# Attention: the maximum's scores in two 64-row halves, with row buffers of their own

## The edit

The maximum's scores get buffers of their own, `q_max` and `k_max`: each head is four products of parts (64 rows instead of 96), two heads stand above each other in 128 partitions, and the two matmuls of a unit use rows 0 to 63 and 64 to 127. The causal part, one 128-column matmul per head before, becomes two of 64 columns with 64 rows per head. The second pass keeps its 96 + 3 rows, with two buffers instead of three, loaded one turn ahead instead of two. The ones in k_rows are set by GpSimd instead of VectorE, the maximum's rows are loaded first, and ORDER is another string.

```diff
-    NBUF = 3
+    NBUF = 2
+    NVROWS = 3
...
+        q_max = [sb(f"q_max{i}", [P, 2, S], BF16) for i in range(NBUF)]
+        k_max = [sb(f"k_max{i}", [P, 2, S], BF16) for i in range(NBUF)]
...
-        ORDER = ("sssvmsmsmssmssmssvsssmvvmssmssmsvsmssmsvmss"
-                 "msvsmsmssmsmsvsmsmmsssvssmsmsvssmsmsvvmsssm")
+        ORDER = ("sssmsvmmsssmsmsssvsssmvvsssmmssmvsssmmsvssm"
+                 "msssvssmmssmsmvmsssmmvsssmmsvsssmmssvvmsssm")
...
+        def load_max_rows(eng, which, G):
+
+            buf = G % NBUF
+            head, tok = (G % 8) * (GH * HD), (G // 8) * S
+            rows, parts = {"q": (q_max, (0, 0, 1, 1)), "k": (k_max, (0, 1, 0, 1))}[which]
+            for s in range(2):
+                for r, part in enumerate(parts):
+                    src = g.scratch[which][part, head + s * 2 * HD:head + (s + 1) * 2 * HD, tok:tok + S]
+                    a = s * HALF_ROWS + r * HD
+                    eng.dma_start(rows[buf][a:a + HD, :, :], src.rearrange("(h r) t -> r h t", h=2)).then_inc(max_rows_loaded[buf], 16)
...
             def turn(G, buf, cycle):
                 if G + 2 < GROUPS:
+                    sp.wait_ge(neg_ready, G + 1)
+                    load_max_rows(sp, "q", G + 2)
+                    load_max_rows(sp, "k", G + 2)
+                if G + 1 < GROUPS:
                     at_least(sp, scored, G * NK)
-                    load(G + 2, (buf + 2) % NBUF)
+                    load_rows(sp, "q", G + 1, (buf + 1) % NBUF)
+                    load_rows(sp, "k", G + 1, (buf + 1) % NBUF)
                 if not is_last(G):
                     sp.wait_ge(ring_done, turned(G))
-                    load_max(after(buf, cycle)[0])
-
+                    load_neg((buf + 1) % NBUF)
+
+            load_max_rows(sp, "q", 0)
             load_rows(sp, "q", 0, 0)
+            sp.dma_start(wo[:], g.wo_in).then_inc(wo_loaded, 16)
+            load_max_rows(sp, "q", 1)
+            load_max_rows(sp, "k", 1)
             sp.wait_ge(rows_loaded[0], LOADS)
-            sp.dma_start(wo[:], g.wo_in).then_inc(wo_loaded, 16)
-            sp.wait_ge(ones_ready, NBUF)
-            load(1, 1)
...
                 for s in range(2):
-                    h = s * 2 + hp
-                    last = nc.tensor.matmul(bank[:, s, 0:w], q_rows[buf][0:ROWS, h, i * P:(i + 1) * P],
-                                            k_rows[buf][0:ROWS, h, half * D:half * D + w], start=True, stop=not diagonal)
-                    if diagonal:
-                        last = nc.tensor.matmul(bank[:, s, w - P:w], triangle[:, 0, :], ident_b[:], start=False, stop=True)
+                    r = slice(s * HALF_ROWS, (s + 1) * HALF_ROWS)
+                    last = nc.tensor.matmul(bank[:, s, 0:w], q_max[buf][r, hp, i * P:(i + 1) * P],
+                                            k_max[buf][r, hp, half * D:half * D + w], start=True, stop=not diagonal)
+                if diagonal:
+                    for part in range(2):
+                        for s in range(2):
+                            r = slice(s * HALF_ROWS, (s + 1) * HALF_ROWS)
+                            a = w - P + part * HALF_ROWS
+                            last = nc.tensor.matmul(bank[:, s, a:a + HALF_ROWS], triangle[r, part, :], ident_b[r, r], start=False, stop=part == 1)
                 last.then_inc(ring_ready, 1)
...
             pe.wait_ge(ready, 1)
-            pe.wait_ge(rows_loaded[0], LOADS)
+            pe.wait_ge(max_rows_loaded[0], MAX_LOADS)
...
-            act.wait_ge(ones_ready, 1)
+            load_max_rows(act, "k", 0)
             load_rows(act, "k", 0, 0)
...
-            for i in range(NBUF):
-                nc.vector.memset(k_rows[i][ROWS:ROWS + 3, :, :], 1.0).then_inc(ones_ready, 1)
```

More of the change, by code:

```diff
@@ L895, in attention @@
         k_rows = [sb(f"k_rows{i}", [P, GH, S], BF16) for i in range(NBUF)]
-        v_rows = [sb(f"v_rows{i}", [P, QT, GH, 32]) for i in range(NBUF)]
+        q_max = [sb(f"q_max{i}", [P, 2, S], BF16) for i in range(NBUF)]
+        k_max = [sb(f"k_max{i}", [P, 2, S], BF16) for i in range(NBUF)]
+        v_rows = [sb(f"v_rows{i}", [P, QT, GH, 32]) for i in range(NVROWS)]
         probs = [sb(f"probs{i}", [P, GH, D]) for i in range(NPROB)]
@@ L906, in attention @@
         ident_b = sb("ident_b", [P, P], BF16)
-        triangle = sb("triangle", [P, 2, P], BF16)
+        triangle = sb("triangle", [P, 3, P], BF16)
         scores = [ctx.enter_context(nc.psum_tensor(f"att_scores{i}", [P, D], F32)) for i in range(NSCORE)]
@@ L913, in attention @@
         rows_loaded = [sem(f"rows_loaded{i}") for i in range(NBUF)]
+        max_rows_loaded = [sem(f"max_rows_loaded{i}") for i in range(NBUF)]
         max_loaded = [sem(f"max_loaded{i}") for i in range(NBUF)]
@@ L934, in attention @@
         LOADS = 12 * 16
+        MAX_LOADS = 16 * 16
+        HALF_ROWS = P // 2
         def queries(half, j):
@@ L1030, in _, with load_neg @@
         def _(sp):
[L1031 to L1035, removed]
+            def load_neg(buf):
                 sp.dma_start(q_rows[buf][ROWS:ROWS + 3, :, :].rearrange("c h (i t) -> c (h i) t", t=P), neg_turned[:]).then_inc(max_loaded[buf], 16)
@@ L1040, in turn @@
                 if G + 2 < GROUPS:
+                    sp.wait_ge(neg_ready, G + 1)
+                    load_max_rows(sp, "q", G + 2)
+                    load_max_rows(sp, "k", G + 2)
+                if G + 1 < GROUPS:
                     at_least(sp, scored, G * NK)
-                    load(G + 2, (buf + 2) % NBUF)
+                    load_rows(sp, "q", G + 1, (buf + 1) % NBUF)
+                    load_rows(sp, "k", G + 1, (buf + 1) % NBUF)
                 if not is_last(G):
                     sp.wait_ge(ring_done, turned(G))
-                    load_max(after(buf, cycle)[0])
+                    load_neg((buf + 1) % NBUF)
+            load_max_rows(sp, "q", 0)
             load_rows(sp, "q", 0, 0)
+            sp.dma_start(wo[:], g.wo_in).then_inc(wo_loaded, 16)
+            load_max_rows(sp, "q", 1)
+            load_max_rows(sp, "k", 1)
             sp.wait_ge(rows_loaded[0], LOADS)
-            sp.dma_start(wo[:], g.wo_in).then_inc(wo_loaded, 16)
-            sp.wait_ge(ones_ready, NBUF)
-            load(1, 1)
             sp.wait_ge(ring_done, NU + 1)
-            load_max(0)
+            load_neg(0)
             turns(turn)
-            sp.wait_ge(max_loaded[(GROUPS - 1) % NBUF], 16 * (GROUPS // NBUF + 1))
+            sp.wait_ge(max_loaded[(GROUPS - 1) % NBUF], 16 * (GROUPS // NBUF))
         @block.tensor
@@ L1098, in score, with value @@
                 if diagonal:
-                    last = nc.tensor.matmul(bank[:, 0:P], triangle[:, 1, :], ident_b[:], start=False, stop=True)
+                    last = nc.tensor.matmul(bank[:, 0:P], triangle[:, 2, :], ident_b[:], start=False, stop=True)
                 last.then_inc(scored, 1)
-            def value(G, buf, t):
+            def value(G, t):
                 half, j = STEPS[t]
@@ L1112, in value @@
                     last = nc.tensor.matmul(o_bank[32 * h:32 * h + 32, a - half * D:z - half * D],
-                                            v_rows[buf][:, j, h, :], probs[t % NPROB][:, h, 0:z - a],
+                                            v_rows[G % NVROWS][:, j, h, :], probs[t % NPROB][:, h, 0:z - a],
                                             start=(j == 0), stop=(j == (QT // 2 - 1 if half == 0 else QT - 1)),
@@ L1119, in turn @@
                 base = ring_base(G)
+                pe.wait_ge(rows_loaded[buf], (cycle + 1) * LOADS)
                 pe.wait_ge(max_loaded[buf], cycle * 16 + 16)
@@ L1126, in turn @@
                         if t == NT - 1:
-                            value(G - 1, (buf + NBUF - 1) % NBUF, t)
+                            value(G - 1, t)
                         else:
-                            value(G, buf, t)
+                            value(G, t)
                     else:
@@ L1139, in turn @@
                             if unit[1] == UNITS[0]:
-                                pe.wait_ge(rows_loaded[(buf + k) % NBUF], (cycle + (buf + k) // NBUF) * LOADS + LOADS)
-                            max_unit(unit[1], base, n, bank, (buf + k) % NBUF)
+                                pe.wait_ge(max_rows_loaded[(G + k) % NBUF], ((G + k) // NBUF + 1) * MAX_LOADS)
+                            max_unit(unit[1], base, n, bank, (G + k) % NBUF)
             pe.wait_ge(ready, 1)
-            pe.wait_ge(rows_loaded[0], LOADS)
+            pe.wait_ge(max_rows_loaded[0], MAX_LOADS)
             for n, u in enumerate(UNITS):
@@ L1147, in _ @@
             turn_max(0, NU, ring[NU % NRING], 1)
-            pe.wait_ge(pool_ready, 2 * NBUF)
+            pe.wait_ge(pool_ready, 2 * NVROWS)
+            pe.wait_ge(ones_ready, NBUF)
             turns(turn)
-            value(GROUPS - 1, (GROUPS - 1) % NBUF, NT - 1)
+            value(GROUPS - 1, NT - 1)
             turn_o(ring_base(GROUPS - 1), 1, ring_bank(GROUPS - 1, 1), GROUPS - 1)
@@ L1186, in _ @@
         def _(pool):
```

(25 more changed lines are left out.)

## What the kernel has to compute

```python
q = (x @ wq).reshape(b, s, H, HD)
k = (x @ wk).reshape(b, s, H, HD)
v = (x @ wv).reshape(b, s, H, HD)
q = _apply_rotary(q, cos, sin)
k = _apply_rotary(k, cos, sin)
scale = 1.0 / jnp.sqrt(jnp.float32(HD))
scores = jnp.einsum('bqhd,bkhd->bhqk', q, k) * scale
causal = jnp.tril(jnp.ones((s, s), dtype=bool))
scores = jnp.where(causal[None, None], scores, jnp.finfo(scores.dtype).min)
probs = jax.nn.softmax(scores, axis=-1)
out = jnp.einsum('bhqk,bkhd->bqhd', probs, v).reshape(b, s, d)
return out @ wo
```

## Where the time went without the edit

| what | value |
|---|---|
| time, median of 3 (lowest, highest) | 1199.02 us (1198.98, 1200.05) |
| the profiled execution: its time, its span | 1200.04 us, 1198.3 us |
| TensorE busy, 700 to 800 us / share of the span | 97.57 us of 100 / 89% |
| VectorE busy, same | 73.75 us / 70% |
| ScalarE busy, same | 67.84 us / 42% |
| granted TensorE clock, 700 to 800 us | 1.00 |
| granted clock and DMA share, 520 to 560 us | 0.50, 0.71 |
| DMA share, 700 to 800 us | 0.34 |
| turns between 620 and 1000 us (12 splits of the maxima by GpSimd) | 12, 31.6 us each |

### One profiled run, no edit

How to read it: one execution, slowest core, us unless ns; L and a number is a source line. 1 busy time by engine, 2 the same in 40 slices (tenths; PEclk the granted TensorE clock), 3 DMA queues, 4 the chain that set the end, 5 groups by cost and what they waited for, 6 DMA issues and landing times. The chain is left out here.

```text
span 1198.3 us, 19825 instructions
## 1 busy us (share of the span) xinstructions
PE 1060.7 (89%) x6878; PEld 687.8 (57%) x6878; DVE 835.0 (70%) x1504; ACT 504.2 (42%) x1090; POOL 263.6 (22%) x413
## 2 busy tenths in 40 slices
PE   1788898888988999907799999999999999998998
PEld 1677676767777878802344444444444444436887
DVE  2788888889765667647577777777777777603575
ACT  1322213222112333300456666666676666672111
POOL 1232378323213656531000000000000000000021
PEclk9899999999998999955899999999999999998999
DMA  9400000000000323354333323233344443000012
GB/s 274 157 0 0 1 1 0 1 0 1 1 5 31 104 82 88 96 105 88 54 55 46 54 42 51 48 47 46 50 55 55 55 54 55 1 1 1 0 52 90
DMA packets 46008, 58.28 MB, mean 49 GB/s; under 512 B 12136, under 2 KB 24808, under 8 KB 45936
## 3 DMA queue, kind: packets, MB, share of 16 engines
q1 hardware_dynamic: 39360, 55.27, 22.9%
q10 hardware_dynamic: 6576, 2.06, 1.1%
HBM read 40.13 MB, written 16.78 MB: 47 GB/s over the span
## 5 line engine op out<-in xcount | busy, mean ns | idle before, releaser
L1241 DVE TENSOR_REDUCE att_part_max<-att_ring 128x2 f32<-128x1024 f32 (+3 forms) x384 | 355.1, 956 | 121.0 <-PE att_ring L1067 74.2
L1170 ACT ACTIVATE att_probs<-att_scores 128x512 f32<-128x512 f32 (+3 forms) x768 | 330.4, 498 | 195.4 <-PE att_scores L1099 157.0
L1067 PE MATMUL att_ring<-att_k_rows,att_q_rows 96*128 96x512 bf16 (+3 forms) x768 | 212.6, 341 | 48.3 <-DVE att_ident_b L1233 30.3
L1096 PE MATMUL att_scores<-att_q_rows,att_k_rows 99*128 99x512 bf16 (+3 forms) x768 | 217.9, 330 | 6.3 <-DMA att_q_rows<-att_neg_turned 3.8
L1112 PE MATMUL att_o<-att_probs,att_v_rows 128*32 128x512 f32 (+3 forms) x1536 | 157.9, 498 | 0.9 <-ACT att_probs L1170 0.7
L1096 PEld LDWEIGHTS att_scores<-att_q_rows,att_k_rows 99*128 99x128 bf16 x768 | 74.9, 98 | 127.4 <-ACT att_probs L1170 78.3
L1067 PEld LDWEIGHTS att_ring<-att_k_rows,att_q_rows 96*128 96x128 bf16 x768 | 69.3, 100 | 128.2 <-DVE att_part_max L1241 52.0
L1070 PE MATMUL att_ring<-att_ident_b,att_triangle 128*128 128x128 bf16 x512 | 106.6, 227 | 0.0
L1202 POOL TENSOR_TENSOR att_neg_parts<-att_neg,att_one 128x32 bf16<-128x32 f32 x16 | 4.0, 251 | 465.0 <-DVE att_neg L1246 465.0
L1099 PE MATMUL att_scores<-att_ident_b,att_triangle 128*128 128x128 bf16 x512 | 102.4, 221 | 0.0
L371 PE MATMUL ffn_y_bank<-w_hi,ffn_xt_lo 128*128 128x512 f32 x192 | 80.0, 417 | 0.7 <-DVE x L547 0.4
(11 more groups left out here) (165 smaller groups left out, 1931.5 us busy)
## 6 DMA issues: line engine op xcount, KB each, us to landing
att_q_rows<-q_parts SPq DMA_DIRECT2D x96, 128.0 KB, 4.4
att_k_rows<-k_parts SPq DMA_DIRECT2D x90, 128.0 KB, 7.1
q_parts<-qkv_parts SPq DMA_DIRECT2D x48, 128.0 KB, 2.3
k_parts<-qkv_parts SPq DMA_DIRECT2D x48, 128.0 KB, 2.3
x<-in_L_attn_data SPq DMA_DIRECT2D x4, 1024.0 KB, 11.9
out<-x SPq DMA_DIRECT2D x16, 256.0 KB, 2.1
v_then_o<-in_L_ffn_W_base SPq DMA_DIRECT2D x1, 1024.0 KB, 6.3
mask_in<-in_L_attn_mask SPq DMA_DIRECT2D x1, 1024.0 KB, 9.6
```

Source lines behind the costliest of these rows:

```text
L1067: last = nc.tensor.matmul(bank[:, s, 0:w], q_rows[buf][0:ROWS, h, i * P:(i + 1) * P], k_rows[buf][0:ROWS, h, half * D:half * D + w], start ...
L1096: last = nc.tensor.matmul(bank[:, 0:z - a], k_rows[buf][0:ROWS + 3, h, j * P:(j + 1) * P], q_rows[buf][0:ROWS + 3, h, a:z], start=True, st ...
L1170: nc.scalar.activation(probs[t % NPROB][:, h, 0:z - a], scores[n % NSCORE][:, 0:z - a], ACT.Exp, scale=float(HD) ** -0.5).then_inc(exped, 1)
L1241: nc.vector.tensor_reduce(part_max[:, :, hp, i, half], bank[:, :, 0:w], AX.X, ALU.max).then_inc(ring_done, 1)
```

## A guess before measuring

TensorE's matmul queue was taken to bound the attention turns. From 1199 us: 34 less over 15 turns (net about 2.3 each), 6 back for VectorE waits, 5 less for the earlier start, about 1166 us, range 1146 to 1190.

## On the chip

Run time went down by 3.5%.

The changed kernel took 1157.64 us (1155.76 to 1158.55, 4 runs), the kernel before beside it 1199.53 us (1198.98 to 1200.50): a ratio of 0.9648, 95% interval 0.9631 to 0.9665, or 41.9 us less. The profiled execution of the changed kernel has a span of 1155.4 us against 1198.3 us.

A forecast was written before the change was run, and what follows sets the result against it.

The forecast's parts named there:

- That TensorE bounds the turns: In the attention turns TensorE's matmul queue is the limit, busy 97.6 us of 100; VectorE 73.8, ScalarE 67.8.
- 3.9 us a turn saved on the main matmuls: Maximum's main matmuls, 7.9 us a turn: two heads in 64-row halves run side by side, saving about 3.9 us.
- a guess of 0.5 us on the causal parts: Maximum's 32 causal matmuls, about 1.7 us a turn: running side by side saves a guessed 0.5 us.
- 2 us a turn for changes of mode: TensorE queue: 18 runs of maximum units, 3.6 us at a full 0.2 us each; taken as 2 us a turn.
- 6 us given back in waits for VectorE's ring: Turns: VectorE, nearer the limit and with only two ring buffers, makes TensorE wait more; 6 us taken back.
- 5 us for an earlier first unit: Before the turns: memsets move to GpSimd and smaller maximum rows come first; first maximum unit about 5 us earlier.
- The strongest way to the other side: Halves don't overlap, or mode changes cost 0.2 us or more with late loads: some 1230 us; slower had chance 0.13.
- The fear that the further loads arrive late: Part of the slower case: extra row loads arrive late while each mode change costs the full 0.2 us or more.

## Looking back

### Why the prediction was right, and where it was not

**The main cause.** TensorE's queue was the limit (97.6 us busy of 100), and the maximum's matmuls of two heads now run at the same time in the two halves of the array: a pair of 512 columns holds the engine 0.23 us instead of 0.44 us. With the same instructions all reading the lower half, so that nothing ran side by side, the kernel took 1230.4 us (1224.25 to 1241.6) instead of 1157.6 us: 73 us more than the changed kernel and 30 us more than the kernel before. The new queue order is the smaller part: by itself, in the kernel before, it gave 1191.65 us, 8.7 us less; with it in place the halves bring 34 us more. The Trainium skill, page "TensorE: Matmul & The Clock Gate", Part 3 on packing small matmuls, says that small matmuls addressed to different tiles of the array run concurrently; this trace agrees, with 0.23 us for two.

**That TensorE bounds the turns (the 31.4 us cycles in which the queue serves one group of four heads): right.** After the change it is busy 99.8 us of 100, with VectorE at 80.4.

**3.9 us a turn saved on the main matmuls and a guess of 0.5 us on the causal parts: right in kind, the second too small.** Four causal matmuls of 64 columns take 0.06 us where two of 128 took 0.115 us, and 16 units a turn make that 0.9 us. Without the overlap a turn took 33.25 us instead of 28.92, so together they are worth 4.3 us of a turn, where the rows add up to 4.8.

**2 us a turn for changes of mode: right in kind, a little small.** The timeline shows 0.09 us on the way into the 64-row mode and 0.09 us on the way out, and the new order has 26 places a turn where a maximum unit stands beside a score: 2.3 us. They are most of what makes the order matter. The old order has 41; with it the halves gave only 18 us (1181.97 against 1200.33 us), and its turn was 30.82 us against 28.92 us. 15 passages of 0.09 us are 1.35 us of that difference of 1.90, and 0.56 us are a stop of the queue at VectorE's ring, 0.80 us long with the old order and 0.24 us with the new one. With the causal part left in 128-row matmuls the kernel took 1181.98 us, 24 us more than with it in the mode of its unit: 8 further passages a turn, and causal parts that take twice as long. The Trainium skill, page "TensorEngine Tiling (Array Packing)", Key Properties, says that changing the tiling mode drains TensorE; by that rule the trace agrees, with 0.09 us each way.

**6 us given back in waits for VectorE's ring: this step failed.** The prediction took VectorE, nearer its limit and behind only two ring buffers, to make TensorE wait more. The queue stopped less: once a turn it stood for VectorE, 0.76 us long before and 0.24 us after; as idle time the trace shows 7.3 us in 12 turns before and 0.2 us in 13 turns after. It is the new order that did this, not the halves. The prediction had priced the order only by its passages and given it no value of its own. With the new order alone, in the kernel before, the stop was 0.22 us and the turn of 30.99 us 0.43 us shorter. The halves added 0.02 us to the stop (0.04 us under the old order), where the prediction had 0.4 us a turn.

The turn, put together from measured turns: 4.3 us for the overlap and 0.4 for the order, less 2.3 for passages, is 2.4 us; 2.50 us was measured (31.42 to 28.92). The prediction's own terms give 3.9 + 0.5 - 2 = 2.4 us (it wrote 2.3), less 0.4 for the waits. So its mechanism was right, and that the sum came within 8.4 us owes something to luck: it had the cost of passages 0.3 us a turn too low and the saving on causal parts 0.4 us too small, which nearly cancel.

**5 us for an earlier first unit, because three memsets leave VectorE and smaller rows come first: about the right size, with the wrong reason in it.** The first maximum unit started 3.95 us earlier, 1.06 us of which came from before the attention. With the ones set by VectorE again the kernel took 1157.62 us, the same: the first unit then still started at 535.86 us, on the arrival of its rows. So with two buffers the move brings nothing on top of the rest; what the third memset and the load order brought apart was not tried.

**What the prediction had not counted** lay behind the first unit. From there to the first split of the maxima took 27.8 us before and 23.7 us after, at a granted clock of 0.50 (the 1.2 GHz level). TensorE was busy 21.3 us of it before and 13.0 us after, and VectorE, with the same 22 us of work, stood idle for 5.6 us before and 2.0 us after. With both halves in the lower rows the stretch was 27.7 us again. Part of these 4 us, perhaps most, went back in the next turn: the clock returned to 1.00 between 577 and 579 us in both kernels, though the changed one was 8.0 us ahead, so it did about 18 us of the turn at the lower level instead of 11 us. An estimate: 7 us more at half the clock are up to 3.5 us. What sets the moment of the rise was not tried.

**The strongest way to the other side** was halves that don't overlap, with about 1230 us. The kernel made so took 1230.4 us. It was the right price for a thing that did not happen. The fear that the further loads arrive late fell too: the DMA share rose to 0.53 and no wait for rows shows in the turns.

The time came at 1157.6 us, for 1166 forecast with a range of 1146 to 1190 us.

### What to carry to other kernels

Where a matmul-bound stage has contractions that fit in half of the array's rows (here 64, reached by dropping two of six product terms where only a maximum is wanted), two of them side by side took half the time here, but every passage between modes takes part of it back (0.09 us each). Count the passages in the queue, run units of one mode together, and keep small companions such as a mask in the mode of the unit they follow: here the halves alone gave 18 us, the order alone 9 us, and both together 42 us. Price a new queue order also for its waits, by running it in the old kernel, and read them from the distances between the starts of matmuls: a stop of 0.24 us in every turn left no idle time in the busy count.

### What was not expected of the hardware

A passage between a 128-row and a 64-row matmul cost 0.09 to 0.11 us in either direction, at a granted clock of 1.00, in the changed kernel and in three made from it. A three-partition memset of 4096 bf16 elements took 3.47 us on VectorE and 7.07 us for two on GpSimd, about the same for each. A start of the attention's matmuls that came some microseconds earlier did not bring the full clock earlier by as much: it rose at about 578.7 us in the kernel before and 577.5 us in the changed one, and with the halves under the old order, which had its first split of the maxima as early as the changed kernel (559.83 and 559.62 us), within 571 to 572 us. With the same matmuls one after another instead of side by side, one turn near the start lasted 47.20 us at a granted clock of 0.64 in the profiled execution, where the turns after it took 33.2 us at 1.00; the changed kernel shows no such turn. What brought either was not tried.
